# Cross attention on stacked 32-row key tiles, its keys and values projected earlier

**Trace summary.** How to read it: one execution, slowest core, us unless ns; L and a number is a source line. 1 busy time by engine, 2 the same in 40 slices (tenths; PEclk the granted TensorE clock), 3 DMA queues, 4 the chain that set the end, 5 groups by cost and what they waited for, 6 DMA issues and landing times.

```text
span 198.9 us, 3342 instructions; the slowest of 8 cores (194.7 to 198.9 us)
## 1 busy us (share of the span) xinstructions
PE 178.1 (90%) x1197; PEld 126.7 (64%) x1197; DVE 132.3 (66%) x346; ACT 95.1 (48%) x233; POOL 72.8 (37%) x119
## 2 busy tenths in 40 slices
PE   7699968999998879993999988899999999899993
PEld 2355745776664536971999945554756554489992
DVE  2425999998923673367479999759987411356665
ACT  2235576667842552251432345350757773374340
POOL 2303999700003540008599330339990000114231
PEclk9999999999999995799699999999999999999999
DMA  5999997000000000000000024000000000000000
GB/s 130 235 307 338 329 342 265 31 17 0 0 3 0 0 0 0 3 0 0 0 3 2 0 56 170 0 3 0 0 0 3 0 5 0 0 0 3 0 0 26
DMA packets 2563, 11.31 MB, mean 57 GB/s; under 512 B 274, under 2 KB 787, under 8 KB 1780
## 3 DMA queue, kind: packets, MB, share of 16 engines
q1 hardware_dynamic: 2548, 11.11, 17.9%
HBM read 10.98 MB, written 0.13 MB: 56 GB/s over the span
## 4 chain that ended last, share of the span: by engine, by line
PE 58%; DVE 25%; ACT 8%; issue 4%; POOL 2%; DMA 2%; DVEq 0%; ACTq 0%
PE PP L235 53%; DVE a_probs L1247 4%; DVE e_max L1577 3%; ACT a_probs L957 3%; DVE e_k_stacked L1379 3%; DVE a_negmax L1231 3%; DVE x_normed L1196 2%; PE PP L651 2%; DMA pack_start<-in_start 2%; ACT e_probsT L1154 1%; DVE b_q_scales L1323 1%; PE PP L455 1%; PE PP L506 1%; DVE bn_parts L1183 1%; POOL b_inv_norms L354 1%
## 5 line engine op out<-in xcount | busy, mean ns | idle before, releaser
L354 POOL TENSOR_TENSOR rstd<-var_eps,minus_half 128x2 f32<-128x2 f32 (+1 forms) x7 | 5.3, 753 | 82.9 <-DVE var_eps L1180 59.5
L235 PE MATMUL PP<-ones_for_clock 128*128 128x512 bf16 x85 | 23.0, 409 | 1.3 <-POOL ones_for_clock L376 1.3
L1154 ACT ACTIVATE e_probsT<-PP 128x512 f32<-128x512 f32 x32 | 17.8, 601 | 7.6 <-PE PP L235 7.3
L1577 DVE TENSOR_REDUCE e_max<-PP 128x2 f32<-128x1024 f32 x16 | 19.0, 1219 | 1.6 <-PE PP L235 1.5
L957 ACT ACTIVATE a_probs<-PP,a_negmax 128x256 f32<-128x256 f32 x32 | 14.8, 472 | 10.8 <-DVE a_negmax L1231 10.8
L1407 DVE SCALAR_TENSOR_TENSOR pack_start<-PP,router,pack_start 128x128 f32<-128x128 f32 x50 | 14.3, 344 | 5.2 <-PE PP L235 5.0
L1079 ACT ACTIVATE silu<-PP 128x512 f32<-128x512 f32 (+1 forms) x17 | 9.9, 582 | 12.7 <-PE PP L235 12.7
L235 PEld LDWEIGHTS PP<-ones_for_clock 128*128 128x128 bf16 x85 | 8.1, 103 | 12.2 <-issue 5.1
L1247 DVE TENSOR_SCALAR a_probs<-a_probs,a_recip 128x256 f32<-128x256 f32 x32 | 13.9, 477 | 0.6
L235 PEld LDWEIGHTS PP<-e_q_with_max,e_k_stacked 128*128 128x128 f32 x64 | 9.2, 188 | 6.5 <-issue 3.7
L235 PE MATMUL PP<-e_q_with_max,e_k_stacked 128*128 128x256 f32 x64 | 12.9, 308 | 0.2 <-ACT e_probsT L1154 0.2
(11 more groups left out here) (256 smaller groups left out, 465.1 us busy)
## 6 DMA issues: line engine op xcount, KB each, us to landing
c_w<-in_w SPq DMA_DIRECT2D x2, 1024.0 KB, 15.6
pack_fw<-in_fw SPq DMA_DIRECT2D x1, 1104.0 KB, 31.6
f_gate<-in_fg SPq DMA_DIRECT2D x1, 1088.0 KB, 21.8
f_up<-in_fu SPq DMA_DIRECT2D x1, 1088.0 KB, 5.9
pack_cw<-in_cw SPq DMA_DIRECT2D x1, 1028.0 KB, 20.6
pack_ew<-in_ew SPq DMA_DIRECT2D x1, 838.0 KB, 22.0
a_wqk<-in_wqk SPq DMA_DIRECT2D x1, 768.0 KB, 10.8
pack_aw<-in_aw SPq DMA_DIRECT2D x1, 768.0 KB, 13.3
```

Source lines behind the costliest of these rows:

```text
L235: return mm_(o, l, r, start=first, stop=last)
L354: nc.gpsimd.tensor_tensor(dst, src, halves[:, 0:src.shape[1]], ALU.pow).then_inc(done, 1)
L1154: A(PTE[k][:, 2 * j * N:(2 * j + 2) * N], pb(turned_bank(u)), ACT.Exp, scale=1.0 / math.sqrt(EY)).then_inc(S["e_exp"], 1)
L1577: V.tensor_reduce(ME[g % 2][:, :].rearrange("p (t j) -> p t j", j=JY)[:, :, j:j + 1], PP[k % 2][:, :].rearrange("p (t m) -> p t m", m=M), ...
```

**Timings so far.**

- median of 3 runs: 206.41 us (204.47 to 209.22)
- profiled execution, span of the slowest core: 198.9 us (cores 194.7 to 198.9)
- PE busy: 178.1 us, 90%
- DVE busy: 132.3 us, 66%
- ACT busy: 95.1 us, 48%
- POOL busy: 72.8 us, 37%
- chain that ended last: PE 58%, DVE 25%, ACT 8%, issue 4%, POOL 2%, DMA 2%

**Computes.**

```python
def _L1_xattn_ref(x, y, Wq, bq, Wk, bk, Wv, bv, W1, b1, W2, b2):   # y: 512 x 96 context
    NUM_HEADS, HEAD_DIM = 16, 8
    q = (x @ Wq + bq).reshape(B, N, NUM_HEADS, HEAD_DIM)            # N = 256
    k = (y @ Wk + bk).reshape(B, M, NUM_HEADS, HEAD_DIM)            # M = 512
    v = (y @ Wv + bv).reshape(B, M, NUM_HEADS, HEAD_DIM)
    scores = jnp.einsum('bnhd,bmhd->bhnm', q, k) * scale
    attn = jax.nn.softmax(scores, axis=-1)
    out = jnp.einsum('bhnm,bmhd->bnhd', attn, v).reshape(B, N, IMAGE_DIM)
    h = jax.nn.relu(out @ W1 + b1)
    return h @ W2 + b2

x = x + _L0_attn_ref(_layernorm(x), ...)            # a
x = x + _L0_xattn_ref(ctx_768, _layernorm(x), ...)  # b
x = x + _L0_ffn_ref(_layernorm(x), ...)             # c, 8 experts
x = x + _L1_attn_ref(_layernorm(x), ...)            # d
x = x + _L1_xattn_ref(_layernorm(x), ctx_768, ...)  # e
x = x + _L1_ffn_ref(_layernorm(x), ...)             # f, 16 experts
```

**Change tried.**

- Keys: one tile per group (`KS[g]`, 128 x 512, nothing masked). A score matmul contracts over the 32 rows of its head, and so do the key-major ones. Two heads of a group follow each other in one unit of scores, each on its own 32 rows; a unit was one head and two query tiles, and is now two heads and one query tile.
- Making the keys: four `e_stack_keys` on DVE, each over 128 x 512, in place of 16; three are at the layer norm of block b, where their projections take the place of 12 filler matmuls, and one is later in b. DVE's key work in c and d, POOL's two key preparations in c, and POOL's clearing of 128 x 4096 at the norm of c are gone.
- Values are projected between b and c, and copied before c.
- POOL clears `NMX` and `VE` at the start of the kernel and not in block b.
- The maxima are written straight into `NMX` as one rounded value; `e_split_maxima` (three small DVE operations per group) is gone.

```diff
-        def keys(k, a=0, b=M, rows=slice(0, P)):
-            k0 = k % (2 * JY) * M
-            return (KS01, KS23)[k // (2 * JY)][rows, k0 + a:k0 + b]
+        def head_rows(j):
+            return slice(j * BY, (j + 1) * BY)
...
@@ gpsimd: now right after the first memsets
+            for g in range(2):
+                nc.gpsimd.memset(NMX[g][:, :].bitcast(f32), 0.0)
+            po.did(nc.gpsimd.memset(VE[:, :], 0.0))
...
@@ gpsimd: at the norm of c, and in c
-            nc.gpsimd.memset(KS23[:, :].bitcast(f32), 0.0).then_inc(S["e_kprep"], 1)
...
-            for g in range(2):
-                pool.wait_ge(S["e_kh"], g + 1)
-                po.did(nc.gpsimd.tensor_scalar(KH[g][:, :], KH[g][:, :], col("ew", "selk"), None, ALU.mult))
-                po.wait()
-                whole = KW[:, g * M:(g + 1) * M]
-                nc.gpsimd.tensor_tensor(whole, KH[g][:, :], whole, ALU.add).then_inc(S["e_kprep"], 1)
...
@@ tensor: the norm of b
-            keep_clock(3, 12)
+            def e_keys(g):
+                mm(pb(KEY_BANKS[g]), col("ew", "wk", g * P, (g + 1) * P, slice(0, DC + 1)),
+                   CTE[0:DC + 1, :]).then_inc(S["e_k"], 1)
+
+            pe.wait_ge(loaded["ew"], 16)
+            pe.wait_ge(S["e_ctx_in"], 16)
+            for g in range(GY - 1):
+                e_keys(g)
             front("b", 6)
...
             b_scores((0, 1), M, TK)
-            keep_clock(6, 9)
+            e_keys(GY - 1)
             pe.wait_ge(S["b_voc"], 1)
+            keep_clock(4, 7)
...
@@ tensor: the norms of d and e
-            e_keys(2)
-            pe.wait_ge(S["c_done"], NT)
-            e_keys(3)
-            keep_clock(3, 3)
+            keep_clock(3, 10)
...
-            keep_clock(3, 8)
+            keep_clock(3, 12)
...
@@ tensor: block e
             def e_scores(k):
-                g, j = k // JY, k % JY
+                g, two, i = k // JY, k % JY // NT, k % NT
...
-                for i in range(NT):
-                    last = mm(PP[k % 2][:, i * M:(i + 1) * M], QS[:, g * N + i * P:g * N + (i + 1) * P],
-                              keys(k))
+                for half in range(2):
+                    rows = head_rows(2 * two + half)
+                    last = mm(PP[k % 2][:, half * M:(half + 1) * M], QS[rows, g * N + i * P:g * N + (i + 1) * P],
+                              KS[g][rows, :])
...
                 for q in range(2):
-                    mt = 2 * k + q
-                    last = mm(pb(turned_bank(u), q * N, (q + 1) * N), keys(JY * g + j, mt * P, (mt + 1) * P), QA[g % 2][:, :])
+                    mt, rows = 2 * k + q, head_rows(j)
+                    last = mm(pb(turned_bank(u), q * N, (q + 1) * N), KS[g][rows, mt * P:(mt + 1) * P], QA[g % 2][rows, :])
...
@@ scalar
+            def e_high_keys(g):
+                act.wait_ge(S["e_k"], g + 1)
+                if g >= 2:
+                    act.wait_ge(S["e_ks"], g - 1)
+                A(KH[g % 2][:, :].bitcast(f32r), pb(KEY_BANKS[g]), ACT.Copy).then_inc(S["e_kh"], 1)
+
+            e_high_keys(0)
             normalise("b")
+            e_high_keys(1)
...
@@ vector
+            def e_stack_keys(g):
+                dve.wait_ge(S["e_kh"], g + 1)
+                V.scalar_tensor_tensor(out=KS[g][:, :], in0=KH[g % 2][:, :], scalar=col("ew", "selk"),
+                                       in1=pb(KEY_BANKS[g]), op0=ALU.mult, op1=ALU.add).then_inc(S["e_ks"], 1)
+
             variance("b")
+            e_stack_keys(0)
             normalise("b")
+            e_stack_keys(1)
+            e_stack_keys(2)
...
-            def e_split_maxima(g):
...
-                nm = NMX[g % 2][:, :].rearrange("p (m c) -> p m c", c=BY)
-                whole, high = (b.rearrange("p (m o) -> p m o", o=1) for b in (ME[g % 2][:, :], MEH[g % 2][:, :].bitcast(f32)))
-                V.tensor_copy(nm[:, :, MX:MX + 1], high)
-                V.tensor_tensor(nm[:, :, MX + 1:MX + 2], whole, high, ALU.subtract).then_inc(S["e_max"], 1)
```

More of the change, by code:

```diff
@@ L135, in decoder @@
         KH = [first.sb(f"e_k_high{i}", M) for i in range(2)]
-        KS01 = first.sb("e_k_stacked01", 2 * JY * M, f32r)
+        KS = [first.sb(f"e_k_stacked{g}", M, f32r) for g in range(GY)]
         QA = [first.sb(f"e_q_with_max{i}", N, f32r) for i in range(2)]
[L138 to L142, removed]
         PTE = [first.sb(f"e_probsT{i}", 2 * JY * N) for i in range(2)]
-        KW = PTE[0]
         bqs_e = first.sb("e_bq_selected", GY)
@@ L187, in decoder @@
         fifth.end()
-        fifth.begin()
-        KS23 = fifth.sb("e_k_stacked23", 2 * JY * M, f32r)
-        fifth.end()
         fifth.keep("fifth_shared")
@@ L222, in decoder @@
         CTE = sb("e_ctxT", M)
+        VE = sb("e_values", MT * HY * BY)
+        NMX = [sb(f"e_negmax{i}", NT * P, f32r) for i in range(2)]
+        identr = sb("e_ident", P, f32r)
         gt = sb("router", 512)
@@ L254, in decoder @@
                  "d_xf d_bq d_q d_qc d_k d_kc d_v d_vc d_vo d_voc d_s d_max d_exp d_pt d_ptc_dve d_ptc_act d_y "
-                 "e_constants e_kprep e_k e_kh e_ks e_v e_vc e_xf e_q e_qh e_qs e_qs_late e_s e_max e_t e_qa e_st e_exp e_u e_uc "
+                 "e_constants e_bqs e_k e_kh e_ks e_v e_vc e_xf e_q e_qh e_qs e_qs_late e_s e_max e_t e_qa e_st e_exp e_u e_uc "
                  "e_ut e_on e_ot e_otc e_h e_hc e_y").split()
@@ L309, in decoder @@
         SUM_BANKS = (6, 0)
-        KEY_BANKS = (5, 4, 6, 5)
-        def maxima_done(k):
-            return k + 1 + k // JY
+        KEY_BANKS = (0, 1, 2, 6)
+        VALUE_BANK = 5
         block = ctx.enter_context(nc.Block())
@@ L379, in _ @@
             nc.gpsimd.memset(base_e[:, :], math.e)
-            po.did(nc.gpsimd.memset(halves[:, :], -0.5))
+            nc.gpsimd.memset(halves[:, :], -0.5)
+            for g in range(2):
+                nc.gpsimd.memset(NMX[g][:, :].bitcast(f32), 0.0)
+            po.did(nc.gpsimd.memset(VE[:, :], 0.0))
             po.wait()
+            nc.gpsimd.memset(VE[:, :].rearrange("p (m c) -> p m c", c=BY)[:, :, EY:EY + 1], 1.0).then_inc(S["ones"], 1)
             inverse_roots(rs[:, 0:NT], vs[:, 0:NT], S["norm_var"], nth(LAYERS, "a"), S["norm_rstd"])
             inverse_roots(rs[:, NT:NT + MT], vs[:, NT:NT + MT], S["x_var"], 1, S["x_rstd"])
+            pool.wait_ge(loaded["start"], 16)
+            nc.gpsimd.tensor_copy(identr[:, :], ident).then_inc(S["e_constants"], 1)
             inverse_roots(RR[:, 0:8], SS[:, 0:8], S["x_ss"], 1, S["x_rr"])
@@ L393, in _ @@
                 inverse_roots(RR[:, 8 + 4 * k:12 + 4 * k], SS[:, 8 + 4 * k:12 + 4 * k], S["b_ss"], k + 1, S[done])
-            nc.gpsimd.tensor_copy(identr[:, :], ident).then_inc(S["e_constants"], 1)
-            for g in range(2):
-                nc.gpsimd.memset(NMX[g][:, :].bitcast(f32), 0.0)
-            po.did(nc.gpsimd.memset(VE[:, :], 0.0))
-            po.wait()
-            nc.gpsimd.memset(VE[:, :].rearrange("p (m c) -> p m c", c=BY)[:, :, EY:EY + 1], 1.0).then_inc(S["e_constants"], 1)
             inverse_roots(rs[:, 0:NT], vs[:, 0:NT], S["norm_var"], nth(LAYERS, "c"), S["norm_rstd"])
             pool.wait_ge(loaded["ew"], 16)
-            nc.gpsimd.tensor_tensor(bqs_e[:, :], col("ew", "bq"), col("ew", "selq").broadcast_to([P, GY]), ALU.mult)
-            nc.gpsimd.memset(KS23[:, :].bitcast(f32), 0.0).then_inc(S["e_kprep"], 1)
+            nc.gpsimd.tensor_tensor(bqs_e[:, :], col("ew", "bq"), col("ew", "selq").broadcast_to([P, GY]),
+                                    ALU.mult).then_inc(S["e_bqs"], 1)
             pool.wait_ge(S["c_lg"], 1)
             nc.gpsimd.tensor_tensor(gt[:, 96:96 + NT * E0], base_e[:, :], gt[:, 64:64 + NT * E0], ALU.pow).then_inc(S["c_exp"], 1)
-            for g in range(2):
-                pool.wait_ge(S["e_kh"], g + 1)
-                po.did(nc.gpsimd.tensor_scalar(KH[g][:, :], KH[g][:, :], col("ew", "selk"), None, ALU.mult))
-                po.wait()
-                whole = KW[:, g * M:(g + 1) * M]
-                nc.gpsimd.tensor_tensor(whole, KH[g][:, :], whole, ALU.add).then_inc(S["e_kprep"], 1)
             split(FGH, FGL, FGR, "fg_in", "fg_split", 0, STG // 2)
@@ L664, in _ @@
             pe.wait_ge(S["b_qh"], 1)
+            pe.wait_ge(S["e_ks"], GY - 1)
             b_scores((0, 1), 0, M)
@@ L682, in _ @@
                 b_scores((HX + u,), M, TK)
+            pe.wait_ge(S["e_ks"], GY)
             for u in range(HX):
@@ L707, in hidden @@
                         pe.wait_ge(S[{"c": "c_lg", "f": "f_exp"}[L]], 1)
+                        pe.wait_ge(S["e_vc"], 1)
                     for which, (wh, wl) in enumerate(((gate, gates), (up, ups))):
@@ L745, in experts @@
                     output(q)
[L748 to L756, removed]
+            for i in range(MT):
+                last = mm(pb(VALUE_BANK, i * D, (i + 1) * D), CTE[0:DC + 1, i * P:(i + 1) * P],
+                          col("ew", "wv", rows=slice(0, DC + 1)))
+            last.then_inc(S["e_v"], 1)
             pe.wait_ge(S["w1_split"], 1)
```

(74 more changed lines are left out.)

**Outcome.** New time over old: 1.0129, so slower.

The changed kernel took 206.44 us, median of 13 runs (205.05 to 210.09), against 204.36 us, median of 13, for the kernel before. The ratio of the two is 1.0129, with a 95% interval of 1.0089 to 1.0169: slightly slower, by 1.3%, where 194.6 us had been forecast. In the profiled execution the slowest core spans 204.3 us, against 198.9 us. (Beside the experiments most runs of the kernel before were disturbed; its undisturbed ones took 202.4 to 204.1 us, and those are compared.)

The account below looks back on a forecast made before the run. Block e was taken as held by PE, with DVE and ACT close behind. Gains of 4.9 (c and its norm) + 0.1 + 1.5 (b) + 0.8 (d) + 4.5 (e) = 11.8 us gave 194.6 us, between 190.0 and 200.0.

Parts of the forecast that it names:

- The norm of c: At the norm of c, a 3.66 us DVE operation beside POOL's clearing falls to about 0.45 us; about 3.2 us gained.
- The low clock at the start of c: Start of c: without TensorE's idle stretch, the 0.92 mean clock over 21 us goes; about 1.7 us more gained.
- Block b: In b, 0.4 us gained against some 0.3 us lost at the norm; full clock up to 3 us, at one half 1.5.
- Block d: In d, three key copies of 2.31 us no longer stand ahead of the key bias; some 0.8 us gained.
- Block e, the clock: In e, held by PE, 4.5 us gained in all, with no clock loss counted in the sum.
- the strongest way to slower: 32-row matmuls or an earlier idle stretch lower e's clock; about 211 us; slower by over 2% had 0.03.
- Block e, the gain at the full clock: In e, pairs on separate rows follow every 0.23 us as in b; sixteen score pairs worth some 3 us, key-major a little more.
- The gain from the removed split of the maxima: In e, removing the split of the maxima gives 0.7 us before the first exponential.

**Why the prediction was wrong.**

The prediction was 194.6 us; 206.44 us were measured, 1.3% over the kernel before.

**The main cause.** With the scores and key-major matmuls of block e on 32 of the 128 rows, the granted clock of TensorE fell from 1.00 to 0.50, the lower of its two levels, some 11 to 14 us into the block, and stayed there for 34 to 37 us, until the attention was done and 128-row fillers ran again, though TensorE was busy for all of 10.00 us in both windows of 10 us that were read on the slowest core. Block e took 56.0 us on the median core and not 45.2 us. Two runs show it from both sides. The kernel before, with nothing changed but those matmuls put on 32 rows, fell to 0.50 on all cores and took 223.1 us beside 203.3 us; some of that is a clock of 0.81 outside the block on four cores, but on the other four the block alone grew from 45.2 to 60.3 us or more. The changed kernel, with them put back on 128 rows (each summing over four heads, a smaller scale in the exponentials, the rest untouched), kept 1.00 and took 193.6 us beside 204.1 us, with e at 44.7 us. So the 32-row tiles cost 11.3 us in block e, and the rest of the change gains some 10 us (193.6 us against 202.4 to 204.1 us of the kernel before).

**The norm of c: right.** That DVE's 3.66 us were the work of POOL clearing 128x4096 beside it was read correctly: without the clearing the same operation took 0.34 us. The Trainium skill, GPSIMD Engine Reference, section Specifications, lists GpSimd's SBUF interfaces as shared with VectorE, with contention for DVE instructions in a 2-port performance mode or with two inputs in SBUF; the two lengths agree with sharing, and no run here shows in which mode this operation ran. The low clock at the start of c, which all 8 cores of the kernel before had, was left on one core of the profiled run; in later runs of the changed kernel's variants it was there on up to four cores, and c took 26.7 us and not 25.2 us on them. Block c with its norm became 5.4 us shorter on the median core, against 4.9 us in the sum.

**Block b: mis-sized.** 1.6 us were taken, mostly for a low clock of 0.81 over 18 us. The block became 0.6 us shorter, 22.7 to 22.1 us. In the profiled run that low clock was on the slowest core alone, which the page shows. There b took 25.8 us, and in the changed kernel 22.1 us, so there the 3 us did come; on the seven other cores b had taken 22.7 us at the full clock, and no clock was to be gained. The next core spanned 198.6 us beside its 198.9 us, so little of this gain could reach the kernel's time. One core's clock was taken for the kernel's.

**Block d: right in kind.** 0.8 us were taken for the three key copies ahead of the key bias; 0.6 us came.

**Block e, the clock: the step that failed.** The sum put the clock's cost in e at nothing and gave no reason, and left the fall to the sentence on the strongest way to slower (32-row matmuls or an earlier idle stretch bring the lower clock, about 211 us), at a chance of 3%. That sentence had the mechanism, but nothing in the sum weighed it. What the runs showed in its place: the fall came on all 8 cores and made e 10.7 us longer, where the sum had it 4.5 us shorter. With 32 fillers put into e, one ahead of each key-major pair, the clock held at 1.00 when they covered 128 rows. When they covered 32 it fell on all 8 cores and stayed down for 37 us or more on five of them, with TensorE busy for 10.00 of 10.00 us, and for 17 to 21 us on the other three. In c of the kernel before, work on 128 rows had the clock back at 1.00 within 7 us. The Trainium skill, TensorE: Matmul & The Clock Gate, section Why this matters for your kernels, asks to keep TensorE continuously busy and to avoid idle gaps. The measurement decides: with the work on 32 rows, unbroken busy time left this clock at 0.50 for 17 us at the least.

**Block e, the gain at the full clock: not realised as priced.** 3 to 4 us had been taken from block b, as if pairs of matmuls on separate halves of the rows followed each other every 0.23 us. There six matmuls of one shape stand together; the third pair starts 0.23 us after the second, but the second 0.34 us after the first, and other work 0.35 us after the third. In e, with the scores alone on 32 rows, the score pair stands between work of other shapes: the pair fell from 0.57 to 0.43 us, the key-major pair ahead of it rose from 0.34 to 0.43 us. Cores at the full clock then took 45.1 us for e, against 44.7 us with no 32-row tiles. With a 128-row filler beside each key-major pair the comparison is 54.0 us on 32 rows against 49.0 us on 128. The Trainium skill, TensorEngine Tiling (Array Packing), section Tiling Modes, says that changing the tiling mode drains TensorE; the 0.28 us that two changes of shape add to a unit of filler and pair agree. Where all had one shape, the 32 rows did gain: with fillers on 32 rows too, the last 14 of 32 key-major pairs and their exponentials took 9.2 us on three cores whose clock had come back, against 10.6 us with pairs and fillers on 128 rows. So the term was not wrong in kind, but it holds only next to the same shape and at the full clock. The gain from the removed split of the maxima did come: with all else on 128 rows e took 44.7 us and not 45.2 us, against 0.7 us in the sum.

**Block f.** It took 25.5 us and not 24.5 us; the granted clock fell to 0.81 for a part of it, on every core of the changed kernel. No experiment was made on this. The Trainium skill, TensorE: Matmul & The Clock Gate, section The HAM clock gate, tells of a 13/16 clock once three cores of a die run dense matmuls; 0.81 agrees with that figure, and no run here tests the condition.

**Left open.** No run had all of e on 32 rows at the full clock without fillers, so what that alone would be worth was not measured. What starts the fall is not settled either. Putting the matmuls on 32 rows also gives TensorE more short waits, since they are done sooner. In 4 us ahead of the fall it was idle for 1.1 us in the changed kernel, and for 0.73 us with 32-row fillers; at the same place it was idle for 0.19 us with all matmuls on 128 rows and not at all with 128-row fillers, and in these two the clock held. Idle time alone does not sort the cases, though: the kernel before was idle for 0.43 us in 4 there and held its clock, and with only the scores on 32 rows TensorE was idle for 0.3 us, and the clock fell on one core of eight. So the waits may have a part in the fall; no run here took them away and left all the work of e on 32 rows. Nor is it known why the clock came back within e on three cores of the kernel with 32-row fillers and on none of the changed kernel.

**What to carry to other kernels.**

Putting a small contraction on its own rows can free the other engines of masking and still slow the kernel, if the stretch is long and TensorE's clock falls with it: read the granted clock of the stretch before and after, on every core, before counting the tiles' gain. Price the gain where the tiles will stand, since a matmul between two others of another shape loses what one in a row of its own kind shows. And take the parts of such a change apart: here the earlier projections, the removed clearings and the removed split are together worth 4 to 5%, and all of it was spent by the one part that looked free.

**What the runs showed of the hardware that was not expected.**

- The clock fell to 0.50 in a block whose scores and key-major matmuls were on 32 rows, and stayed there for over 30 us under work that kept TensorE busy in 10.00 of 10.00 us; with half of that work on 32 rows it fell on one core of eight (202.1 us against 187.4 to 192.0 us), and that core set the time.
- Fillers of 128 rows held the clock and fillers of 32 rows, at the same places, did not (202.94 us and 209.79 us).
- A filler and a key-major pair took 0.75 us together when their tile shapes differed and 0.47 us when both were on 128 rows; two such units took 0.56 us together when all of it was on 32 rows, each unit on rows of its own, and 1.02 us on 128 rows.
